# Routed experts in units of 128 slots in place of 256, in a graph network on one core

### What is the reference?

```python
def _moe(tokens, router_w, w1, b1, w2, b2):            # layer 0: w1 (8, 256, 256), w2 (8, 256, 256)
    ...
    rw, re = jax.lax.top_k(probs, TOP_K)               # TOP_K = 2
    ...
    for e in range(E):
        h = jax.nn.gelu(tokens @ w1[e] + b1[e], approximate=False)
        y = h @ w2[e] + b2[e]
        out = out + combine[:, e:e + 1] * y

def _L1_ffn_ref(x, Wr, br, ln_g, ln_b, W1, b1, W2, b2): # W1 (8, 256, 1024), W2 (8, 1024, 256)
    ...
    xe = xn[None, :, :] * ln_g[:, None, :] + ln_b[:, None, :]
    h = jax.nn.gelu(jnp.einsum('end,edh->enh', xe, W1) + b1[:, None, :], approximate=False)
    y = jnp.einsum('enh,ehd->end', h, W2) + b2[:, None, :]
    ...
    out = (weights[:, :, None] * sel).sum(axis=1)
```

### Which lines change?

One constant is halved; all else follows from it.

```diff
-UNIT = 256
+UNIT = 128
 UT = UNIT // 128
 UNITS = round_up((2 * N + 8 * (UNIT - 1)) // UNIT, 4)
 MAX_UNITS = -(-N // UNIT)
```

### Where does the old version spend its time?

The page is one execution under the profiler, slowest core; times in us unless marked ns, Lnnn a source line. Parts: engine busy times, 40 slices in busy tenths (PEclk is TensorE's granted clock), DMA queues, the critical chain, the costliest instruction groups (busy, mean ns, idle before and its releaser), DMA issues. The chain is left out here.

```text
span 6281.1 us, 67325 instructions
## 1 busy us (share of the span) xinstructions
PE 4325.7 (69%) x19120; PEld 3230.0 (51%) x19120; DVE 2488.3 (40%) x4980; ACT 1122.2 (18%) x2534; POOL 2403.9 (38%) x2356
## 2 busy tenths in 40 slices
PE   4888863545436266679997299925566999755579
PEld 2555542333325144459997288813344777534345
DVE  3577775555712444425655200042223222222243
ACT  0233320000112100013232133200001333100022
POOL 0466646776432466620001300036663000266620
PEclk8788876777668688899998599967778999877778
DMA  1222212333246332321001356423333000133310
GB/s 54 75 82 83 81 51 81 90 91 87 79 115 193 95 87 84 89 93 41 7 7 51 105 176 194 131 65 91 91 91 98 1 1 1 57 92 90 91 36 17
DMA packets 310628, 493.23 MB, mean 79 GB/s; under 512 B 80848, under 2 KB 229698, under 8 KB 310179
## 3 DMA queue, kind: packets, MB, share of 16 engines
q0 software_dynamic: 121984, 289.15, 16.1%
q1 hardware_dynamic: 188320, 199.96, 10.0%
HBM read 418.84 MB, written 69.88 MB: 78 GB/s over the span
## 5 line engine op out<-in xcount | busy, mean ns | idle before, releaser
L2147 POOL DMA_INDIRECT gathered_rows<-k_table,index x1176 | 1159.3, 986 | 1325.6 <-ACT index L2136 790.3
L2233 PE MATMUL sum_ps<-gathered_rows,hit 128*125 (+1 forms) x3328 | 1054.9, 475 | 855.8 <-issue 537.3
L2233 PEld LDWEIGHTS sum_ps<-gathered_rows,hit 128*125 128x125 f32 (+1 forms) x3328 | 743.6, 234 | 1166.5 <-issue 1041.6
L109 POOL DMA_INDIRECT gathered_rows<-k_table,index x416 | 450.8, 1084 | 349.4 <-issue 214.1
L887 PE MATMUL ps_sum<-summand,hit 128*125 128x261 f32 x832 | 301.7, 524 | 341.4 <-DVE summand L864 195.4
L109 POOL DMA_INDIRECT gathered_rows<-v_table,index x416 | 431.5, 1037 | 194.2 <-issue 133.6
L2217 DVE TENSOR_TENSOR node_sums<-node_sums,sum_ps 125x256 f32 x244 | 102.5, 420 | 903.1 <-DMA composed<-in_L_gnn_b 432.4
L887 PEld LDWEIGHTS ps_sum<-summand,hit 128*125 128x125 f32 x832 | 203.2, 257 | 439.8 <-issue 397.6
L1628 POOL DMA_INDIRECT choice<-y_slots,slots x100 | 124.3, 1243 | 669.0 <-DMA y_slots<-y 639.2
L2136 ACT ACTIVATE index<-src_of_chunk 128x4 int32<-128x4 int32 x294 | 59.3, 205 | 1645.1 <-DMA gathered_rows<-k_table,index 1575.0
L1710 DVE TENSOR_TENSOR y<-out_ps,b 128x256 f32<-128x256 f32 x128 | 54.3, 424 | 736.9 <-PE out_ps L1658 736.9
(11 more groups left out here) (460 smaller groups left out, 6990.0 us busy)
## 6 DMA issues: line engine op xcount, KB each, us to landing
w<-in_L_ffn_W SPq DMA_DIRECT2D x64, 1024.0 KB
gathered_rows<-k_table,index POOLq DMA_INDIRECT x1592
w<-in_L_ffn_w SPq DMA_DIRECT2D x64, 256.0 KB
rows<-x_slots SPq DMA_DIRECT2D x64, 256.0 KB
y_slots<-y SPq DMA_DIRECT2D x64, 256.0 KB
x_slots<-zeros SPq DMA_DIRECT2D x1, 8192.0 KB, 32.5
b<-in_L_ffn_b SPq DMA_DIRECT2D x64, 128.0 KB
gathered_rows<-v_table,index POOLq DMA_INDIRECT x416
```

Of the source, the lines that this page charges most:

```text
L109: pool.indirect_dma_start(self.rows[:, slot, i, :], None, self.table, bass.IndirectOffsetOnAxis(self.index[:, slot, i:i + 1], 0)).then_inc ...
L2147: pool.indirect_dma_start(self.rows[:, (q % SLOTS) * CHUNKS + c, :], None, self.table, bass.IndirectOffsetOnAxis(self.index[:, q % SLOTS, ...
L2233: mm = pe.matmul(sum_ps[0:rows, k % banks, 0:D], hit[:, g % (lead + 1), i * chunks + c, :], gather.rows[:, ds(first[i] + c, 1), :].rearran ...
```

### How fast was the old version?

| what | value |
|---|---|
| median of 3 runs | 6277.57 us (6275.47 to 6289.7) |
| the profiled execution's own time | 6282.96 us |
| its span | 6281.1 us |
| TensorE matmul busy | 4325.7 us (69%) |
| VectorE busy | 2488.3 us (40%) |
| GpSimd busy | 2403.9 us (38%) |
| ScalarE busy | 1122.2 us (18%) |
| expert matmuls of the first layer (line 1649) | 291.0 us |
| expert matmuls of the second layer (line 1658) | 294.2 us |

### What did the forecast say?

The prediction took SyncE's issuing queue to bound the first expert stage and TensorE the second: 6277.6 + 83 - 22 + 5 (collisions) = 6343 us, 8 times in 10 between 6315 and 6380 us.

### Faster or slower?

Slower: a run takes 0.86% more time than it did.

The changed kernel takes 6336.34 us (median of 9 runs, 6323.69 to 6344.72); the kernel before takes 6281.46 us in 10 runs on the same chips. The ratio is 1.0086, 95% interval 1.0074 to 1.0099: slower by 0.86%, about 54 us.

A forecast was written before the change was run, and what follows sets the result against it.

The forecast's parts named there:

- 52 turns at 4.1 us and 17 us of start and tail, 230 us: First expert stage: SyncE's loop turn stays 4.1 us whatever its transfers hold; 213 us plus about 17 us, +83 us.
- The DMA engines don't limit the first stage: First expert stage: DMA would carry 0.9 MB per 4.1 us turn, 220 GB/s, below the earlier 234 GB/s at 0.78 share.
- a unit of 7.9 us, 444 us, -22 us: Second expert stage, TensorE-bound: layers of 3.7 and 3.6 us plus 0.6 us per unit; 56 units 444 us, against 466.
- +5 us for collisions: Second expert stage: weights fetched every 7.9 us, 315 GB/s in all, put DMA share near 0.97; 5 us added.
- narrow records: Second stage's first layer: TensorE records with 126 moving columns, about 0.12 us each against 0.22 for 256.
- The sum: Whole kernel: 6277.6 + 83 - 22 + 5 = 6343 us.
- The other side: First stage: turn shrinks with transfer size, TensorE paces at 2.9 us a unit, +15 us; kernel about 6270 us.

### Why was the prediction right?

**The cause.** The kernel became slower because the first expert stage (hidden width 256) is paced by SyncE issuing six transfers per unit, about 4.1 us a turn, and the number of units rose from 32 to 56. The stage, from its first matmul to the first gather of its results, went from 149.3 to 229.8 us. The second stage (hidden width 1024), paced by TensorE, fell from 474.8 to 440.0 us. With the small units in the second stage alone the kernel took 0.9946 of the time before (interval 0.9931 to 0.9961), so the loss is the first stage's.

**First stage: 52 turns at 4.1 us and 17 us of start and tail, 230 us.** Measured 229.8 us: 52 turns at a mean of 4.13 us, and 15 us of start and tail; the 17 us had been read from no row. That it is the count of issues and not the bytes was shown from both sides: one more transfer of 1 KB per unit made the stage 29.8 us longer, half the weight bytes made it only 2.7 us shorter, and the store moved to ScalarE's queue made it 22.7 us shorter with every byte the same. The increase was forecast as 83 us, from a stage of about 147 us; by the same marks on both sides, first matmul to first gather, it was 80.5.

That the 4.1 us came out so exactly was in part luck. It was the length of one turn of the kernel before, where the 28 turns averaged 4.55 us: every fourth is about half a microsecond longer, and some issues took up to 1.8 us in place of 0.4. In the changed kernel a turn without a held-up issue is about 0.15 us shorter, as the rows and results of a unit are half as large, and the few issues that were held up lost less, so the mean came down to the length of the turn that was read. With 4.55 us the same sum would have given 254 us.

The reading that carried this: in the kernel before, the stage looked bound by TensorE (93% busy), but SyncE's queue had waited only 10.8 us in it for a freed buffer, 9.7 us of it before its first turn. Two resources were near their limits at once: TensorE had 4.3 us of work per unit (137 / 32), SyncE's turn took 4.55 us. Smaller units took work off the first (TensorE fell to 62% busy) and none off the second.

**The DMA engines don't limit the first stage.** Forecast 220 GB/s, measured 222 in mid-stage at a share of 0.75. The Trainium skill's page "DMA: Bandwidth & Descriptors" (section "Issuing engines are not separate DMA queues") states that starting transfers from several engines only saves the issuing sequencer's time, "which is usually small relative to the DMA itself". The trace agrees with the first half: with one of the six transfers moved to ScalarE's queue the stage was 22.7 us shorter. The second half, said of the usual case, doesn't hold in this stage: by an estimate from the share the DMA engines are busy 0.75 x 4.1 = 3.1 us a unit, SyncE's turn is 4.1 us, and there the measurement decides.

**Second stage: a unit of 7.9 us, 444 us, -22 us, and +5 us for collisions.** The mechanism held, the size was off: the stage lost 34.8 us, where the sum had -17. A unit took 7.74 us. The first layer took 3.57 us and not 3.7, the turn of the next rows and the wait for the activation 0.62 us as forecast, the second layer 3.55 us and not 3.6: the lengths of rows hold the tail of the last record, and the distance of starts is what counts. The forecast's own row for narrow records (24 in 2.94 us, 0.1225 us each) would have given 3.9 us for 32 and not 3.7; the steady distance was 0.112 us. Over 56 units 0.16 us are 9 us, and 56 x 7.9 is 442 us, not 444. The 5 us for collisions weren't needed: at a DMA share of 0.99 and 324 GB/s, in mid-stage, TensorE waited for no load. The forecast also left out start and tail, 6.6 us on top of 56 units at 7.74 us, so the stage took 440.0 us where it had 449 with the collisions. The other half of the miss is the base: the stage of the kernel before was 474.8 us from first matmul to first gather, where the forecast took 466 us.

**The sum.** Forecast 6343 us, measured 6336.34 us. The two stages explain 45.7 us of a difference that the ratio puts at 46 to 62 us; the stages' misses (-2.5 and -17.8 us) are partly offset by some 10 us elsewhere. In the profiled executions these lie outside the two stages; no run here explains them, and the kernel before alone spreads from 6266 to 6290 us. So the total came out 7 us off where the two stages were 20 us off: some 10 us elsewhere and a base 4 us above the one forecast from (6281.5 and 6277.6 us) hid the rest, which is luck.

**The other side.** It would have been faster if a turn of SyncE shrank with the transfers. It did so only by about 0.15 us in 4.3: for half the bytes the issue of the rows went from 0.38 to 0.33 us and that of the store from 0.41 to 0.35.

### What carries over to other kernels?

When a loop over tiles is cut finer, count per turn what doesn't shrink: transfers issued, addresses computed, weights fetched again. An issuing queue has no busy share on the page; how little it waited in the stage, and the distance of its turns in the timeline, tell whether it is the limit. Here the right size differs by stage, since the 256-wide stage has 4.1 us of issuing against about 2.5 us of matmul work per small unit, and the 1024-wide one 7.7 us of matmul work.

### What did the runs show of the hardware?

- A transfer issued by SyncE cost its queue mostly 0.33 to 0.46 us, with little regard to its size: 0.35 us for 1 KB, 0.91 us for two weight loads of 256 KB each and 0.90 us for two of 1 MB each, 0.82 us for two of 128 KB. One more transfer of 1 KB, with the instructions around it, made a turn of the loop 0.46 us longer, and the mean turn, which holds the longer issues too, 0.57 us.
- In every run a few single issues of the first stage took 0.8 to 2.2 us. It happened at a DMA share of 0.59 as at 0.84, and what holds them up stays open.
- TensorE ran for 350 us beside 324 GB/s of DMA at a share of 0.99 without a wait for a load, with four buffers. Whether a little more traffic would have tipped it wasn't tried.
- The mean granted clock in the first stage went from 0.97 to 0.90, with TensorE waiting about 1.7 us in every unit. It didn't set the pace there, since TensorE waited for rows anyway.
